# A macaron layer on one core: statistics of the first chunk ahead of the constants, biases by transfer, x in two parts, another table of places

**Profile.** The page is one execution under the profiler, slowest core; times in us unless marked ns, Lnnn a source line. Parts: engine busy times, 40 slices in busy tenths (PEclk is TensorE's granted clock), DMA queues, the critical chain, the costliest instruction groups (busy, mean ns, idle before and its releaser), DMA issues. The chain is left out here.

```text
span 1147.3 us, 29447 instructions
## 1 busy us (share of the span) xinstructions
PE 1022.5 (89%) x11041; PEld 825.0 (72%) x11041; DVE 688.4 (60%) x2097; ACT 644.9 (56%) x1377; POOL 569.6 (50%) x708
## 2 busy tenths in 40 slices
PE   2599899899999999999999999999999999785760
PEld 1456666588878888888787888888888887685650
DVE  5435567655657875687658775687568654620413
ACT  1033243476767766676767776776767677453330
POOL 1022324732466547564657555754755466644414
PEclk9578998999999999999999999999999999998785
DMA  5059110466465745565566547574556656787651
GB/s 117 12 131 186 30 38 1 117 201 169 157 197 177 201 152 145 170 181 165 158 201 186 156 132 201 156 203 148 140 179 181 192 180 190 211 274 237 199 196 43
DMA packets 116467, 180.98 MB, mean 158 GB/s; under 512 B 12360, under 2 KB 79464, under 8 KB 116328
## 3 DMA queue, kind: packets, MB, share of 16 engines
q1 hardware_dynamic: 108136, 162.32, 48.7%
q0 software_dynamic: 8192, 16.79, 5.0%
HBM read 145.10 MB, written 38.68 MB: 160 GB/s over the span
## 5 line engine op out<-in xcount | busy, mean ns | idle before, releaser
L750 DVE TENSOR_REDUCE part_max<-ps_quad 128x6 f32<-128x768 f32 x256 | 233.2, 952 | 153.2 <-PE ps_quad L419 151.6
L620 ACT ACTIVATE probs<-ps_quad 128x768 f32<-128x768 f32 x256 | 194.8, 807 | 135.0 <-PE ps_quad L445 134.6
L656 ACT ACTIVATE act<-ps_ring,weights 128x128 f32<-128x128 f32 x736 | 207.4, 374 | 75.4 <-PE ps_ring L539 72.7
L974 POOL TENSOR_SCALAR_AFFINE_SELECT probs<-probs 128x512 f32<-128x512 f32 x256 | 162.9, 648 | 173.3 <-ACT probs L620 169.5
L539 PE MATMUL ps_ring<-tile_t,weights 128*128 128x128 f32 x1472 | 206.1, 288 | 18.2 <-DVE tile_y L879 15.6
L539 PEld LDWEIGHTS ps_ring<-tile_t,weights 128*128 128x128 f32 x1472 | 185.3, 199 | 33.6 <-issue 29.3
L548 PE MATMUL ps_ring<-weights,act 128*128 128x128 f32 x1472 | 200.5, 281 | 4.0 <-ACT act L656 2.8
L548 PEld LDWEIGHTS ps_ring<-weights,act 128*128 128x128 f32 x1472 | 180.4, 193 | 23.2 <-issue 17.2
L979 POOL TENSOR_TENSOR rstd<-var_eps,power 128x4 f32<-128x4 f32 x56 | 57.7, 1030 | 223.6 <-DVE var_eps L706 223.0
L1032 POOL DMA_INDIRECT picked<-sorted_outputs,place x128 | 124.0, 969 | 89.5 <-issue 85.4
L1019 POOL DMA_INDIRECT sorted_rows<-h_rows,place x128 | 124.3, 971 | 51.4 <-issue 34.6
(11 more groups left out here) (130 smaller groups left out, 1373.4 us busy)
## 6 DMA issues: line engine op xcount, KB each, us to landing
weights<-expert_weights SPq DMA_DIRECT2D x184, 578.0 KB, 5.1
tile_rows<-sorted_rows SPq DMA_DIRECT2D x56, 192.0 KB, 5.5
sorted_outputs<-tile_y SPq DMA_DIRECT2D x56, 192.0 KB
query_key_parts<-qk SPq DMA_DIRECT2D x32, 256.0 KB, 3.9
k<-query_key_parts SPq DMA_DIRECT2D x64, 64.0 KB
q<-query_key_parts SPq DMA_DIRECT2D x64, 64.0 KB
sorted_rows<-zeros SPq DMA_DIRECT2D x2, 1472.0 KB, 11.1
xs<-in_L_attn_x SPq DMA_DIRECT2D x8, 256.0 KB, 6.9
```

The lines of the kernel that those rows point to most:

```text
L620: sc.activation(probs[:, r % PROBS, 2 * a:2 * a + 2, :], ps_quad[:, 2 * a:2 * a + 2, 0:3 * P], ACT.Exp, scale=HD ** -0.5).then_inc(pair_fr ...
L656: ins = sc.activation(act[:, k % ACTS, f, :], bank(use)[:, f * P:(f + 1) * P], ACT.Gelu_apprx_tanh, bias=weights[:, k % WEIGHTS, 2 * F + f ...
L750: dve.tensor_reduce(part_max[:, :, heads, j].rearrange("p c i -> p i c"), ps_quad[:, heads, 0:3 * P].rearrange("p i (c k) -> p i c k", c=3 ...
L974: pool.affine_select(out=both, in_=both, compare_op=ALU.is_ge, fill=0.0, base=0, pattern=[[0, 2], [0, 2], [1, P]], channel_multiplier=-1). ...
```

**Timings so far.**

| | before |
|---|---|
| time, median of 3 | 1150.16 us |
| profiled execution: its own time / its span | 1149.1 us / 1147.3 us |
| PE busy | 1022.5 us (89%) |
| DVE busy | 688.4 us (60%) |
| ACT busy | 644.9 us (56%) |
| POOL busy | 569.6 us (50%) |

**Computes.**

```python
def ffn(x):                                   # 16 heads, 8 experts, top 2, F = 512
    q, k, v = split(x @ w_qkv)
    attn = softmax(mask(q @ k.T / sqrt(8)), causal)
    h = layernorm(x + (attn @ v) @ w_o, g1, b1)
    w = top2_renormalised(softmax(h @ wg))
    h1 = gelu(einsum('bsd,edf->ebsf', h, w1) + bb1)
    y = einsum('ebsf,efd->ebsd', h1, w2) + bb2
    return layernorm(h + sum_e(w_e * y_e), g2, b2)

def dilated(x):                               # rate 4, segments of 64
    xs = x.reshape(B, g, 64, 4, 128)
    p = softmax(einsum('bgqrd,bgkrd->brgqk', xs, xs) / sqrt(128))
    return einsum('brgqk,bgkrd->bgqrd', p, xs).reshape(B, S, 128) / 4

x = x + 0.5 * ffn(norm(x))
x = x + dilated(norm(x))
x = x + 0.5 * ffn(norm(x))
```

**Modification.** Prologue of DVE: the clearing of `values` goes to POOL, behind the powers of chunk 0, and the eight key rows (`k4`) are written behind `norm_apply` 0. PE's waits for constants and small inputs go to the pieces that use them. ACT halves g2 and b2 behind `project` 0, 1. The turning of bb1 on PE and its copy on ACT go; `pack` takes bb1 from its input with eight transfers, one for each expert, 512 elements of 4 bytes each. SP asks for chunks 0 and 1 of x at the start and for chunks 2 to 7 behind `spread` 0, 0. All entries of `PLACES` are new; the larger moves are shown.

```diff
-    "shift": -0.045, "norm": -4.508, "norm_apply": -3.888, "spread1": -3.012, "spread0": -2.796,
-    "values": -2.407, "residual": 3.022, "rank": 11.872, "scatter0": 11.873, "scatter1": 12.705,
-    "scatter2": 12.961, "scatter3": 13.1, "load_tiles0": 13.626, "store": 26.357,
+    "shift": -0.083, "norm": -4.552, "norm_apply": -3.671, "spread1": -2.602, "spread0": -2.597,
+    "values": -2.919, "residual": 6.134, "rank": 11.816, "scatter0": 11.759, "scatter1": 11.905,
+    "scatter2": 12.148, "scatter3": 12.846, "load_tiles0": 14.055, "store": 27.058,
...
             sp.dma_start(xs[:, 0:TT, :], x_tiles[0]).then_inc(x_in[0], 16)
-            sp.dma_start(wqkv[:, :], w_qkv).then_inc(small_in, 16)
+            sp.dma_start(wqkv[:, :], w_qkv).then_inc(w_in, 16)
+            sp.dma_start(xs[:, TT:2 * TT, :], x_tiles[1]).then_inc(x_in[1], 16)
...
-            sp.dma_start(bb1_rows[:, :], bb1.rearrange("e (c p) -> (e c) p", p=P)).then_inc(small_in, 16)
...
-            for c in range(1, CHUNKS):
-                sp.dma_start(xs[:, TT * c:TT * (c + 1), :], x_tiles[c]).then_inc(x_in[c], 16)
+            def load_rows():
+                for c in range(2, CHUNKS):
+                    sp.dma_start(xs[:, TT * c:TT * (c + 1), :], x_tiles[c]).then_inc(x_in[c], 16)
...
-                sp.wait_ge(bias_ready, 1)
-                sp.dma_start(packed_of[:, :, 2 * F:2 * F + FC].rearrange("e p c -> p e c"),
-                             bb1_t[:, :].rearrange("p (e c) -> p e c", e=E)).then_inc(packed_in, 16)
+                for e in range(E):
+                    sp.dma_start(packed_of[e, :, 2 * F:2 * F + FC], bb1[e].rearrange("(c p) -> p c", p=P),
+                                 allow_slow_non_contiguous=True).then_inc(packed_in, 16)
...
+                if (kind, *at) == ("spread", 0, 0):
+                    load_rows()
...
-            pe.wait_ge(small_in, 16 * SMALL)
             pe.wait_ge(const_pool, CONSTANTS_POOL)
-            pe.wait_ge(const_dve, CONSTANTS_DVE)
-            pe.transpose(ps_quad[:, 0, 0:E * FC], bb1_rows[:, :], ident[0:E * FC, 0:E * FC]).then_inc(bias_turned, 1)
-            pe.wait_ge(bias_ready, 1)
...
-            sc.wait_ge(small_in, 16 * SMALL)
-            sc.activation(g2_half[:, :], g2_row[:, :], ACT.Copy, scale=0.5)
-            sc.activation(b2_half[:, :], b2_row[:, :], ACT.Copy, scale=0.5)
-            sc.wait_ge(bias_turned, 1)
-            sc.activation(bb1_t[:, :], ps_quad[:, 0, 0:E * FC], ACT.Copy).then_inc(bias_ready, 1)
+            def halve():                                   # behind project 0, 1
+                sc.wait_ge(small_in, 16 * SMALL)
+                sc.activation(g2_half[:, :], g2_row[:, :], ACT.Copy, scale=0.5)
+                sc.activation(b2_half[:, :], b2_row[:, :], ACT.Copy, scale=0.5).then_inc(halved, 1)
...
-            step(dve.memset(values[:, :, :, :, :], 0.0))
+            dve.memset(q4[:, :, :, :], 0.0)
             dve.memset(shift_cols[:, :, :, :], 0.0)
-            dve.memset(q4[:, :, :, :], 0.0)
...
-            settle()
-            dve.memset(values[:, :, :, :, HD:HD + 1], 1.0)
...
+            def key_rows():                                # behind norm_apply 0
+                dve.wait_ge(const_dve, 2)
+                for par in range(2):
+                    for j in range(GROUPS):
+                        ins = dve.tensor_scalar(k4[:, par, j, :], row_of[:, j:j + 1].broadcast_to([P, TOK]), -1.0,
+                                                None, ALU.mult)
+                ins.then_inc(const_dve, 1)
...
-            pool.wait_ge(bias_ready, 1)
+            def clear_values():                            # behind the powers of norm 0
+                pool.memset(values[:, :, :, :, :], 0.0).then_inc(values_cleared, 1)
+                pool.wait_ge(values_cleared, 1)
+                pool.memset(values[:, :, :, :, HD:HD + 1], 1.0).then_inc(values_cleared, 1)
```

More of the change, by code:

```diff
@@ L47 @@
 PLACES = {
[L48 to L52, removed]
[5 rows of a table removed]
-    "end_norm_apply": 24.923, "end_add": 25.042, "store": 26.357, "long_norm": 25.061, "long_norm_apply": 25.313,
-    "long_turn": 25.609, "long_scores0": 25.846, "long_scores1": 26.152, "long_values0": 26.721,
-    "long_values1": 27.033,
+    "scores0": -2.066, "scores1": -1.539, "exps0": 0.291, "exps1": 0.8, "weigh0": 1.41, "weigh1": 1.528,
+    "scores2": -0.986, "scores3": -0.598, "exps2": 1.251, "exps3": 1.692, "weigh2": 2.022, "weigh3": 2.331,
+    "shift": -0.083, "rows0": 2.642, "rows1": 2.731, "norm": -4.552, "norm_apply": -3.671, "turn": -3.546,
+    "project1": -3.387, "spread1": -2.602, "project0": -3.019, "spread0": -2.597, "values": -2.919, "residual": 6.134,
+    "merge": 5.206, "attn_out": 5.473, "mid_norm": 5.491, "mid_norm_apply": 6.101, "turn_mid": 6.978, "route": 7.185,
[5 rows of a table added]
+    "end_norm_apply": 24.931, "end_add": 25.158, "store": 27.058, "long_norm": 25.25, "long_norm_apply": 25.376,
+    "long_turn": 25.474, "long_scores0": 25.89, "long_scores1": 26.464, "long_values0": 27.246,
+    "long_values1": 27.334,
 }
@@ L160, in build @@
         wqkv, wo, wgate = sb("wqkv", [P, 3 * D]), sb("wo", [P, D]), sb("wgate", [P, E])
-        bb1_rows, bb1_t = sb("bb1_rows", [E * FC, P]), sb("bb1_t", [P, E * FC])
         g1_row, b1_row = sb("g1_row", [P, D]), sb("b1_row", [P, D])
@@ L218, in build @@
         ps_ring = ctx.enter_context(nc.psum_tensor("ps_ring", [P, RING, 512], F32))
-        small_in, x_in = sem("small_in"), sems("x_in", CHUNKS)
+        w_in, small_in, x_in = sem("w_in"), sem("small_in"), sems("x_in", CHUNKS)
         const_dve, const_pool = sem("const_dve"), sem("const_pool")
-        bias_turned, bias_ready, packed_in = sem("bias_turned"), sem("bias_ready"), sem("packed_in")
+        halved, packed_in, values_cleared = sem("halved"), sem("packed_in"), sem("values_cleared")
         zeroed = sem("zeroed")
@@ L277, in tile_of @@
             return k // TILES, k % TILES
-        SMALL = 8
-        PACKED = 3 + E
+        SMALL = 6
+        PACKED = 2 + 2 * E
         CONSTANTS_POOL = 4
@@ L386, in project @@
                 use = ("project", m, which)
+                if m == 0:
+                    pe.wait_ge(w_in, 16)
                 freed(pe, ("turn", m))
@@ L405, in scores @@
                 no = QUAD_NO["scores", n, j]
+                if no == 0:
+                    pe.wait_ge(const_dve, CONSTANTS_DVE)
                 for a in range(2):
@@ L488, in attn_out @@
                 use = ("attn_out", m)
+                if m == 0:
+                    pe.wait_ge(small_in, 16 * SMALL)
                 freed(pe, ("merge", m))
@@ L684, in _ @@
                     pieces[kind](*at)
+                if (kind, *at) == ("project", 0, 1):
+                    halve()
         @block.vector
@@ L739, in project_values @@
                 use = ("values", m)
+                if m == 0:
+                    dve.wait_ge(values_cleared, 2)
                 if m >= 2:
@@ L949, in _ @@
                               ).then_inc(const_dve, 1)
[L950 to L955, removed]
+            def key_rows():
[5 more added lines that the diff above has]
+                ins.then_inc(const_dve, 1)
             pieces = {"norm": norm, "norm_apply": norm_apply, "project": project, "values": project_values,
@@ L965, in _ @@
                     pieces[kind](*at)
+                if (kind, *at) == ("norm_apply", 0):
+                    key_rows()
         @block.gpsimd
@@ L994, in residual @@
             def residual(m):
+                if m == 0:
+                    pool.wait_ge(halved, 1)
                 pool.wait_ge(xn_ready, m + 1)
@@ L1001, in mid_norm_apply @@
                     pool.wait_ge(combined, m - KEPT + 1)
+                if m == 0:
+                    pool.wait_ge(small_in, 16 * SMALL)
                 pool.wait_ge(mid_ready, m + 1)
@@ L1071, in _ @@
             ins.then_inc(const_pool, 1)
-            pool.wait_ge(bias_ready, 1)
+            def clear_values():
+                pool.memset(values[:, :, :, :, :], 0.0).then_inc(values_cleared, 1)
+                pool.wait_ge(values_cleared, 1)
+                pool.memset(values[:, :, :, :, HD:HD + 1], 1.0).then_inc(values_cleared, 1)
             pieces = {"exps": exps, "residual": residual, "norm": norm, "mid_norm": mid_norm,
-                      "mid_norm_apply": mid_norm_apply, "scatter": scatter, "gather": gather, "end_norm": end_norm, "end_norm_apply": end_norm_apply, "long_norm": long_norm,
-                      "long_scores": long_scores}
+                      "mid_norm_apply": mid_norm_apply, "scatter": scatter, "gather": gather, "end_norm": end_norm,
+                      "end_norm_apply": end_norm_apply, "long_norm": long_norm, "long_scores": long_scores}
             for kind, *at in ORDER["POOL"]:
@@ L1079, in _ @@
                     pieces[kind](*at)
+                if (kind, *at) == ("norm", 0):
+                    clear_values()
```

**Forecast.** PE was taken to bound the kernel after a serial head. From 1150.2 us, 6.2 came off for the head, 0.5 was added for the x request, about 0.5 came off for waits: 1144 us, between 1135 and 1153.

**Effect.** The kernel became slower: 1159.31 us, median of 10 runs (1155.78 to 1163.35), against 1146.22 us for the kernel before (10 runs, 1143.62 to 1150.62). By the medians that is 13.1 us more. The profiled execution took 1158.89 us, its span 1157.2 us.

What follows compares the result with a forecast made beforehand.

Steps and rivals of the forecast that it cites:

- The sum: Whole kernel: 1150.2 - 6.2 + 0.5 = 1144.5, less about 0.5 for waits at both ends, giving 1144 us.
- the last sentence on the rivals: Eight bias transfers in 4-byte pieces: a smaller risk, delaying only the first experts' weights and whatever queues behind; no size.
- The head: Serial chain before the first scores: clearing `values` and key rows leave its front, statistics 6.2 us earlier, reaching the end.
- The later request for x: Six chunks of x, requested after the query read, may disturb that read; 0.5 us taken off the gain.
- The rival by the table: Twelve scatters ahead of POOL's selections: PE waiting 2 us in each of eight sets costs 16 us, 1160 us; slower: 0.14.
- A table of places can win little there: Middle of the kernel, PE busy 199.30 of 200.00 us: new places gain little; nothing counted for the table.

**Why the prediction was wrong.**

The prediction said 1144 us, from 1135 to 1153, and faster as the likeliest. The kernel took 1159.31 us against 1146.22 us, slower by 13.1 us. The sum had started from 1150.16 us, the median of three executions; ten gave 1146.22 us, so the same terms would have given about 1140 us.

**The main cause** is the transport of the bias rows of the experts (`bb1`) into the packed expert weights. The change replaces one transfer of 1024 pieces of 16 bytes by eight transfers with together 4096 pieces of 4 bytes, on the queue that also carries every job's queries and keys. They stood in front of 2944 KB of zeros and of job 2's keys and queries (a job is 512 tokens on their way through one feed-forward block). SP, the engine that issues these transfers, needed 13.61 us to issue them instead of 6.41 us, the DMA engines were 27% busy at 14 GB/s from 97 to 108 us (70% and 171 GB/s before), and TensorE waited 13.0 us for job 2's queries where it had waited 2.5 us. With the old way of the bias rows put back, the kernel otherwise as changed, it took 1145.85 us, with the same eight transfers left as they were but issued behind job 2's queries it took 1145.56 us. So 13.5 to 13.8 us hung on these transfers, and on their place in the queue. With the old table of places they cost 10.8 us (1152.10 against 1141.31 us). The whole adds up so: the new head alone gave 4.7 us, the eight transfers took 10.8 us, and the new table took 7.2 us more, which makes a loss of 13.3 us against 1145.99 us, the kernel before as measured beside these runs. With the old table and the eight transfers the kernel, at 1152.10 us, was still inside the range; it took both to leave it.

The Trainium skill, "DMA: Bandwidth & Descriptors", section "Rules for kernel authors", says that a transfer whose last dimension is not contiguous becomes one descriptor (one piece to move) for each element, and advises to rearrange it. The trace agrees on the count: packets under 512 bytes rose from 12,360 to 15,528, by 3,168. 4096 - 1024 = 3,072 of these are the pieces. The other 96 fit 16 packets for each transfer more: storing the same 1024 pieces by eight transfers instead of one added 112, 16 for each of seven, and the change has seven more stores but one read of the bias rows less.

**The step that failed** was the last sentence on the rivals: the eight bias transfers "are a smaller risk: they delay only the start of the first experts' weights, and whatever queues behind them". The mechanism was named in its last four words and given no time. What queues behind them are the zeros, and then the keys and queries of job 2, for which TensorE already waited 2.5 us in the kernel before. SP had 5.0 us to spare there, between the zeros (past them at 107.25 us) and the write of the keys (112.30 us). The small pieces held it until 114.48 us, although it had started on them 5.1 us earlier, and the round trip of keys and queries, now right behind the zeros, took 5.4 us longer, so that TensorE waited 13.0 us. I had not looked at what SP issues between 60 and 125 us. The row for the old bias transfer, 6.41 us for 16 KB, stood in the trace and would have been the warning.

**The head was right in its mechanism and mis-sized.** I had put 6.2 us on the two pieces that leave the chain ahead of the first statistics, the clearing of the tile `values` and the writing of the key rows. The statistics even started 7.2 us earlier (6.10 against 13.30 us), as a wait of 0.80 us between two clearings and the writing of ones into `values` left the front of VectorE too, but TensorE turned the first chunk only 4.3 us earlier. The moved clearing of `values` runs on GpSimd from 8.64 us for 3.52 us, and the first two applications of the norm on VectorE, beside it, took 3.51 and 3.32 us (they overlap) where they had taken 0.34 us. The four together took 4.09 us instead of 1.11 us. These 3 us were in no term of the sum. The Trainium skill, "SBUF — State Buffer", section "SBUF: two separate sides", describes a port pair that GpSimd shares with a VectorE instruction in a mode that uses both ports; whichever starts first holds it from start to end while the other blocks. The trace agrees in shape: the clearing started first, by 0.09 us, and the first application ended 0.1 us behind it, at 12.24 us; in which mode the application ran is not shown. It was so in all six profiled kernels with the new head, but no run took the clearing away, so that this would give the 3 us back is not shown.

**The later request for x** (six of its eight chunks are asked for behind job 0's query read) was priced at 0.5 us, and the size fits: from the start of the query read to the first scores it took 6.43 us instead of 5.80 us. No run put the request alone back. With the head's part of the change alone, in the old table and with the old bias way, the kernel took 1141.31 us, 4.7 us less than before (1145.99 us, ratio 0.9961). This is near the 5.7 us of the sum, and the lead did reach the end.

**The rival by the table** had the right size, 1160 us, by luck: the reason was wrong. I had TensorE waiting for GpSimd's causal selections behind a burst of twelve scatters on that engine; no wait for a selection stands in TensorE's list. Nothing was kept for the table in the sum, and that step failed too: with the new head and the old bias way the table cost 4.5 us (1145.85 against 1141.31 us), beside the eight transfers 7.2 us (1159.31 against 1152.10 us). Part of it stands in the middle: 8 jobs (job 6 to job 14) take 500.1 to 501.8 us in the five kernels with the new table, and 495.2 to 496.1 us in the three with the old one; the kernels before and after had the full clock there, and TensorE busy for 99.7% of it. So even a full TensorE is not indifferent to the order of its pieces, which I had assumed ("A table of places can win little there"). By itself on the kernel before the table cost only 1.5 us (ratio 1.0022): in the trace it was 3.5 us ahead at job 6, and it got 3.6 us back between the last two rankings of tokens (3.0 us behind at the one, 0.6 us ahead at the other). Why the middle is slower is open: in the trace TensorE changes between matmuls on 32 rows or columns and full ones 336 times there instead of 328, but no run isolates that.

**What to carry to other kernels.**

A transfer is priced by the pieces it is cut into and by what stands behind it in the same queue, also when nobody waits for the transfer itself: look for the next urgent transfer on that queue and its slack. Data that is needed over 100 us later, as the biases here, belongs behind the transfers that an engine is about to wait for: that move alone gave 13.8 us against the changed kernel. When a long clearing moves to GpSimd to free VectorE, check what VectorE does beside it.

**What the runs showed of the hardware that was not expected.**

- Eight transfers of 512 elements of 4 bytes from HBM to HBM, 16 KB in all, took SP 8.37 us to issue right behind the small reads of the queries, and 13.61 to 14.21 us behind 4608 KB of expert weights. From 97 to 108 us, with these weights through, the DMA engines showed 27% busy at 14 GB/s, so neither their share nor their rate gives such a queue away.
- SP's issue time holds what it waits for: the same two issues of zeros took 3.92, 6.86, 9.17, 11.61 and 12.35 us in five kernels, and the issue of one write of keys 4.7 us instead of 0.34 us when it came behind the small pieces and the zeros without a pause.
- The same 1024 pieces stored by eight transfers instead of one added 112 packets under 512 bytes, 16 for each transfer more.
- Beside a clearing on GpSimd of 3.52 us two instructions on VectorE took 3.51 and 3.32 us that otherwise took 0.34 us, in all six profiled kernels that had it there.
